# Values stationary in column halves with fp32 probabilities moving, denominators from added key tiles

**Profile.** How to read it: one execution, slowest core, us unless ns; L and a number is a source line. 1 busy time by engine, 2 the same in 40 slices (tenths; PEclk the granted TensorE clock), 3 DMA queues, 4 the chain that set the end, 5 groups by cost and what they waited for, 6 DMA issues and landing times.

```text
span 662.2 us, 15839 instructions
## 1 busy us (share of the span) xinstructions
PE 620.0 (94%) x6616; PEld 444.3 (67%) x6616; DVE 525.9 (79%) x958; ACT 522.5 (79%) x636; POOL 322.9 (49%) x419
## 2 busy tenths in 40 slices
PE   8988999999999999999999999999999998999985
PEld 6555566587666767667675776767676686778684
DVE  5968796987887978886989769879787779682986
ACT  4968888888888789887888978887898876887741
POOL 2643153554637546256555637366462356342643
PEclk9979999999999999999999999999999999999997
DMA  4000010000001000010000100010000100010001
GB/s 147 1 17 1 0 34 2 1 1 17 2 1 34 17 1 3 1 33 18 1 2 1 33 2 1 1 31 4 2 1 1 34 1 2 1 34 1 2 2 48
DMA packets 14736, 8.94 MB, mean 14 GB/s; under 512 B 705, under 2 KB 14282, under 8 KB 14666
## 3 DMA queue, kind: packets, MB, share of 16 engines
q1 hardware_dynamic: 14666, 7.94, 4.2%
HBM read 5.84 MB, written 2.10 MB: 12 GB/s over the span
## 4 chain that ended last, share of the span: by engine, by line
PE 59%; ACT 31%; DVE 4%; issue 4%; POOL 2%; POOLq 0%; ACTq 0%; DVEq 0%
PE bank L317 15%; PE score L370 14%; ACT prob L728 10%; ACT prob L720 10%; PE acc L402 7%; PE acc L395 5%; PE bank L352 5%; PE acc L397 4%; ACT sq L704 4%; PE bank L422 4%; ACT kT L673 2%; DVE p_lo L1114 1%; ACT late L682 1%; PE score L325 1%; DVE p_hi L1112 1%
## 5 line engine op out<-in xcount | busy, mean ns | idle before, releaser
L916 POOL TENSOR_SCALAR_AFFINE_SELECT prob<-prob 128x256 f32<-128x256 f32 x128 | 64.3, 526 | 283.0 <-ACT prob L728 283.0
L720 ACT ACTIVATE prob<-score 128x768 f32<-128x768 f32 (+1 forms) x192 | 160.9, 884 | 33.5 <-PE score L370 31.5
L370 PE MATMUL score<-qT,kT 64*128 64x512 f32 (+3 forms) x1024 | 165.9, 451 | 3.0 <-issue 2.0
L728 ACT ACTIVATE prob<-prob,exp_bias 128x1792 f32<-128x1792 f32 (+1 forms) x128 | 167.2, 1361 | 0.0
L395 PE MATMUL acc<-vs,p_hi 128*128 128x65 f16 x896 | 128.3, 193 | 7.5 <-DVE og L1125 3.9
L1114 DVE TENSOR_TENSOR p_lo<-prob,p_hi 128x1792 f16<-128x1792 f32 x64 | 132.4, 2069 | 2.2
L402 PE MATMUL acc<-vs,prob 128*128 128x65 f32 x768 | 134.1, 284 | 0.0
L397 PE MATMUL acc<-vs,p_hi 128*128 128x64 f16 x896 | 128.1, 194 | 0.0
L397 PE MATMUL acc<-vs,p_lo 128*128 128x64 f16 x896 | 127.7, 193 | 0.0
L395 PE MATMUL acc<-vs,p_lo 128*128 128x65 f16 x896 | 127.5, 192 | 0.0
L370 PEld LDWEIGHTS score<-qT,kT 64*128 64x128 f32 x1024 | 85.4, 186 | 62.3 <-issue 36.2
(11 more groups left out here) (145 smaller groups left out, 875.8 us busy)
## 6 DMA issues: line engine op xcount, KB each, us to landing
xin<-in_L_attn_tokens_dram SPq DMA_DIRECT2D x8, 256.0 KB, 2.9
xres<-in_L_attn_tokens_dram SPq DMA_DIRECT2D x8, 256.0 KB, 3.2
out_dram<-res SPq DMA_DIRECT2D x7, 256.0 KB, 2.4
prob<-in_L_attn_Wkv_dram SPq DMA_DIRECT2D x2, 256.0 KB, 4.2
prob<-in_L_attn_Wq_dram SPq DMA_DIRECT2D x1, 384.0 KB, 4.3
w_out<-in_L_attn_Wout_dram SPq DMA_DIRECT2D x1, 256.0 KB
out_dram<-res SPq DMA_DIRECT2D x2, 128.0 KB, 1.8
late<-dft_dram SPq DMA_DIRECT2D x1, 192.0 KB
```

What stands on the lines that cost most here:

```text
L370: mm = pe.matmul(s[:, h, at:at + N - j * P], kT[i % 2][rows, j * P:(j + 1) * P], qT[i % 2][rows, g, j * P:N], start=True, stop=True)
L720: act.activation(prob[q % 3][:, at:at + 2 * w].rearrange("p (g n) -> p g n", g=2), score[(UNITS * k + u) % 2][:, :, 0:w], ACT.Tanh).then_i ...
L728: act.activation(prob[q % 3][:, part], prob[q % 3][:, part], ACT.Exp, bias=exp_bias[:, 0:1], scale=SOFTCLAMP * DH ** -0.5).then_inc(exp_do ...
L916: gp.affine_select(out=blk, in_=blk, compare_op=ALU.is_ge, fill=0.0, base=0, pattern=[[0, 2], [1, P]], channel_multiplier=-1).then_inc(mas ...
```

**Starting point.**

| what | value |
|---|---|
| time, median of 3 | 661.83 us (659.63 to 664.45) |
| profiled execution | 663.97 us, its span 662.2 us |
| TensorE (PE) busy | 620.0 us, 94% |
| VectorE (DVE) busy | 525.9 us, 79% |
| ScalarE (ACT) busy | 522.5 us, 79% |
| GpSimd (POOL) busy | 322.9 us, 49% |
| chain that ended last | PE 59%, ACT 31%, DVE 4% |
| granted TensorE clock | 0.988 of full speed |

**Reference program.**

```python
sim = jnp.einsum('bhgid,bhjd->bhgij', q, k)
sim = jnp.tanh(sim / SOFTCLAMP) * SOFTCLAMP
sim = sim * DH ** (-0.5)
sim = jnp.where(causal, neg, sim)
attn = jax.nn.softmax(sim, axis=-1)
out = jnp.einsum('bhgij,bhjd->bhid', attn, v)
out = out.transpose(0, 2, 1, 3).reshape(b, n, H * DH)
return out @ Wout
...
x = x + _layernorm(_L0_attn_ref(_layernorm(x, axis=-1), ...), axis=-1)
x = x + _layernorm(_L0_ffn_ref(_layernorm(x, axis=-1), ...), axis=-1)
```

**Modification.** The values become the stationary operand, in fp32, and the probabilities move: one matmul per head and key tile, the two heads in column halves (64 columns each) of TensorE, with the output transposed as the projection wants it. The fp16 splits of probabilities and values go. VectorE adds the probabilities of the key tiles instead, and TensorE sums them over the partitions with 32-column stationary tiles of zeros and ones (`pick[:, t]` has ones in every fourth column from t on), so that each of four rows of the result holds the denominators of one query tile. Their reciprocals go to DRAM and come back broadcast over 64 partitions. The weighting of a pair comes two pairs later in program order. Exp is one instruction without a bias, the mask three; the scaling of the value weights to fp16's range in the setup goes. The diff, cut to its core:

```diff
-P_HALF = 1792
-HALF_J = 2
+P_BUFS, S_BUFS = 4, 3
+V_BUFS = [3, 3, 3, 2]
+TILE_C = 32
...
+            def spread_den(b, i):
+                n = PAIRS * b + i
+                wait(sp, *copied(*den_use(b, i)))
+                for g in range(G):
+                    wait(sp, spread_done[g], 32 * n)
+                sp.dma_start(den_rows, rden[:]).then_inc(rden_stored, 16)
+                wait(sp, rden_stored, 16 * (n + 1))
+                for g in range(G):
+                    wait(sp, og_done, G * n + g - 1)
+                    for h in range(2):
+                        sp.dma_start(spread[g][h * DH:(h + 1) * DH, :],
+                                     den_of[g, h:h + 1, 0:N].broadcast_to([DH, N])).then_inc(spread_done[g], 16)
...
+                for i in range(PAIRS - 1):
+                    spread_den(b, i)
...
             def values(b, par, k):
-                q = UN * b + k
-                wait(pe, og_done, q)
-                wait(pe, lo_done, q + 1)
-                wait(pe, mask_done, 4 * (q + 1))
+                q, g = UN * b + k, k % G
+                wait(pe, og_done, q - 1)
+                wait(pe, mask_done, 3 * (q + 1))
                 if q == 0:
                     pe.wait_ge(m_step, 3)
                 if k == 0:
-                    wait(pe, v16_done, 2 * HALF_J * (b + 1))
-                    for t in range(HALF_J, T):
+                    for t in range(T):
                         wait(pe, *copied(*tile_use(b, t, 3)))
-                for h in range(2):
-                    head = 2 * (k // G) + h
-                    for t in range(T):
-                        o = acc[:, h, t * (DH + 1):(t + 1) * (DH + 1)]
-                        for j in range(t + 1):
-                            at = P_AT[j][h] + (t - j) * P
-                            if j < HALF_J:
-                                for part, pr in enumerate((p_hi, p_lo)):
-                                    pe.matmul(o, pr[k % 2][:, at:at + P], vs16[par][:, j, head, 0:DH + 1],
-                                              start=(j == 0 and part == 0), stop=False)
-                                    mm = pe.matmul(o[:, 0:DH], pr[k % 2][:, at:at + P],
-                                                   vs16[par][:, j, head, DH + 2:], start=False,
-                                                   stop=(j == t and part == 1))
+                for j in range(T):
+                    for h in range(2):
+                        head = 2 * (k // G) + h
+                        mm = pe.matmul(acc[h * DH:(h + 1) * DH, g, j * P:N],
+                                       vs[j][b % V_BUFS[j]][:, head * DH:(head + 1) * DH],
+                                       prob[q % P_BUFS][:, P_AT[j][h]:P_AT[j][h] + N - j * P],
+                                       start=(j == 0), stop=(j == T - 1))
+                mm.then_inc(av_done, 1)
+            def denominators(b, i):
+                q = UN * b + G * i
+                use = den_use(b, i)
+                wait(pe, sum_done, 3 * (q + G))
+                wait(pe, *vacant(*use))
+                for t in range(T):
+                    for g in range(G):
+                        for h in range(2):
+                            rows = slice((2 * g + h) * TILE_C, (2 * g + h + 1) * TILE_C)
+                            if t == 0:
+                                src = prob[(q + g) % P_BUFS][:, P_AT[0][h]:P_AT[0][h] + P]
                             else:
-                                vs = vs32[j][b % len(vs32[j])]
-                                mm = pe.matmul(o, prob[q % 3][:, at:at + P], vs[:, head, :],
-                                               start=False, stop=(j == t))
-                mm.then_inc(av_done, 1)
-            def o_transposes(b, p, tiles):
-                wait(pe, o_done, PAIRS * (p + 1))
-                for t in tiles:
-                    wait(pe, *vacant(b, "ot", t))
-                    for c in range(4):
-                        mm = pe.transpose(bank_of(b, "ot", t)[:, c * P:(c + 1) * P],
-                                          otok[:, t, c * P:(c + 1) * P], ident[:])
-                    mm.then_inc(written(b, "ot", t)[0], 1)
+                                src = p_sum[(q + g) % S_BUFS][:, h, (t - 1) * P:t * P]
+                            mm = pe.matmul(bank_of(*use)[rows, 0:P], pick[:, t, :], src, start=(t == 0),
+                                           stop=(t == T - 1))
+                mm.then_inc(written(*use)[0], 1)
             def out_project(b):
...
-                for t in (T - 2, T - 1):
-                    wait(pe, *copied(b, "ot", t))
+                wait(pe, o_done, PAIRS * b)
                 wait(pe, *vacant(b, "op"))
                 for t in range(T):
                     for c in range(4):
-                        mm = pe.matmul(bank_of(b, "op")[:, t * P:(t + 1) * P], oT[:, t, c, :], w_out[:, c, :],
+                        mm = pe.matmul(bank_of(b, "op")[:, t * P:(t + 1) * P], oT[:, c, t * P:(t + 1) * P], w_out[:, c, :],
...
-                        o_transposes(b, p, (0, 1))
+                        out_project(b)
...
+                    if i >= 1:
+                        denominators(b, i - 1)
+                    elif post:
+                        denominators(p, PAIRS - 1)
...
-            def o_copy(b, tiles):
-                for t in tiles:
-                    wait(act, *written(b, "ot", t))
-                    act.copy(oT[:, t].rearrange("p c n -> p (c n)"), bank_of(b, "ot", t)[:])\
-                       .then_inc(copied(b, "ot", t)[0], 1)
...
-                for part in (slice(0, P_HALF), slice(P_HALF, P_LEN)):
-                    act.activation(prob[q % 3][:, part], prob[q % 3][:, part], ACT.Exp, bias=exp_bias[:, 0:1],
-                                   scale=SOFTCLAMP * DH ** -0.5).then_inc(exp_done, 1)
+                act.activation(prob[q % P_BUFS][:], prob[q % P_BUFS][:], ACT.Exp, scale=SOFTCLAMP * DH ** -0.5)\
+                   .then_inc(exp_done, 1)
...
             def mask(b, k):
                 q = UN * b + k
-                pr = prob[q % 3]
+                pr = prob[q % P_BUFS]
+                wait(gp, exp_done, q + 1)
                 blocks = (pr[:, 0:1024].rearrange("p (g n) -> p g n", g=2)[:, :, 0:P],
-                          pr[:, 1024:1792].rearrange("p (g n) -> p g n", g=2)[:, :, 0:P])
-                for n, blk in enumerate(blocks):
-                    wait(gp, exp_done, 2 * q + 1)
+                          pr[:, 1024:P_LEN].rearrange("p (g n) -> p g n", g=4)[:, :, 0:P],
+                          pr[:, 1792:P_LEN].rearrange("p (g n) -> p g n", g=2)[:, :, 2 * P:])
+                for count, blk in zip((2, 4, 2), blocks):
                     gp.affine_select(out=blk, in_=blk, compare_op=ALU.is_ge, fill=0.0, base=0,
-                                     pattern=[[0, 2], [1, P]], channel_multiplier=-1).then_inc(mask_done, 1)
-                wait(gp, exp_done, 2 * q + 2)
-                for n, at in enumerate((0, 256)):
-                    blk = pr[:, P_HALF:P_LEN].rearrange("p (g n) -> p g n", g=2)[:, :, at:at + P]
-                    gp.affine_select(out=blk, in_=blk, compare_op=ALU.is_ge, fill=0.0, base=0,
-                                     pattern=[[0, 2], [1, P]], channel_multiplier=-1).then_inc(mask_done, 1)
+                                     pattern=[[0, count], [1, P]], channel_multiplier=-1).then_inc(mask_done, 1)
...
-            def halves(b, k):
+            def sums(b, k):
                 q = UN * b + k
-                wait(ve, mask_done, 4 * q + 2)
-                wait(ve, av_done, q - 1)
-                ve.tensor_copy(p_hi[k % 2][:], prob[q % 3][:, 0:P_HALF]).then_inc(hi_done, 1)
-                wait(ve, hi_done, q + 1)
-                ve.tensor_tensor(p_lo[k % 2][:], prob[q % 3][:, 0:P_HALF], p_hi[k % 2][:], ALU.subtract)\
-                  .then_inc(lo_done, 1)
-            def weigh(b, k, post):
-                q, i, g = UN * b + k, k // G, k % G
-                wait(ve, av_done, q + 1)
-                ve.reciprocal(rden[:], acc_o[:, :, :, DH]).then_inc(rden_done, 1)
-                wait(ve, rden_done, q + 1)
-                if g == 0:
-                    wait(ve, o_done, PAIRS * b + i)
-                ve.tensor_tensor(og[g][:], acc_o[:, :, :, 0:DH],
-                                 rden[:].rearrange("p g (t o) -> p g t o", o=1).broadcast_to([P, 2, T, DH]),
-                                 ALU.mult).then_inc(og_done, 1)
-                if g == 1:
-                    wait(ve, og_done, q + 1)
-                    if k == 1 and post:
-                        wait(ve, *written(b, "ot", T - 1))
-                    ve.tensor_tensor(otok[:, :, 2 * i * DH:2 * (i + 1) * DH].rearrange("p t (h d) -> p h t d", h=2),
-                                     og[0][:], og[1][:], ALU.add).then_inc(o_done, 1)
+                pr, s = prob[q % P_BUFS], p_sum[q % S_BUFS]
+                first = pr[:, 0:1024].rearrange("p (h n) -> p h n", h=2)[:, :, P:]
```

(196 more changed lines are left out.)

30 lines of the change are left out of this document (2 added, 28 removed).

**After the run.** Run time went up by 6.1%.

The changed kernel takes 704.8 us (median of 4) against 660.78 us before: ratio 1.061, 95% interval 1.055 to 1.067. It is slower, and outside the predicted range. The ratio leaves out one run of the four, 711.0 us at the lowest granted clock (0.948).

What follows compares the result with a forecast made beforehand. The prediction took TensorE as the bound, busy 620.0 of 662.2 us: 620 - 42 + 32 - 15 = 595 busy us, and with the old 42 us of gaps, slightly less at best, about 630 us, range 598 to 695.

Steps and rivals of the forecast that it cites:

- half a pair's period, 9 us, lies between; I expect it nearly hidden: Loop of denominators, reciprocal, DRAM store and broadcast load (some 5 us for both), then weighting: 9 us available, nearly hidden.
- stays off the path: VectorE loses 132.4 + 76.0 us of splitting, gains 113 us of additions, and so does not bound the kernel.
- with the old 42 us of gaps: TensorE's idle time stays at the old 42 us, slightly less at best, giving about 630 us.
- 595 us busy: TensorE's busy sum: 620, minus 42 (value product), plus 32 (denominators), minus 15 (output transposes).
- The column halves do overlap: Value product: if column halves overlap like the scores' row halves, 2.53 us per unit, 0.65 less, 42 us in all.
- Four 32-column tiles together: Denominators on TensorE: 16 matmuls of 128 columns per pair, four tiles at once, about 1.0 us, plus 32 us.
- the rival named for the slower side: Column tiles do not overlap on TensorE: 826 us busy, near 860 us; slower by over 1% was given 0.27.
- VectorE's additions: Three additions of 1536 elements per unit, at the old subtraction's 1.15 ns per element: 113 us.

**Why the prediction was wrong.**

**The main cause of the slower time is VectorE's program order.** In the changed kernel a value product needs the weighting of the unit two before it, and the weighting of a pair stands at the top of VectorE's iteration, behind a sum of squares (and at times inverse norms) for a later batch. In six places that sum of squares stood waiting for ScalarE's squares (21.3 us of TensorE's waiting), in six others VectorE was working it and the inverse norms off (12.3 us). TensorE's wait for the weighting rose from 3.9 to 38.1 us. With the weighting moved ahead of those sums, and nothing else, the kernel took 671.91 us instead of 704.8, and the wait fell to 7.3 us: 32.9 of the 44 us that the change cost. The weighting had stood behind the same sums before, at little cost (the 3.9 us): there a value product needed the weighting of the unit before, and the one placed in the middle of an iteration released the product at the top of the next; now pairs are weighed whole, at the top of the iteration, for a product of that same iteration. That the engine takes its program in order is also what the Trainium skill says (TensorE: Matmul & The Clock Gate, Architectural detail: the array is 16× 32×32, not 1× 128×128: VectorE and ScalarE are strict FIFO). The trace agrees: the weighting at 351.12 us starts as the sum of squares ends, 2.3 us after its last transfer should have landed.

**The step that failed: "half a pair's period, 9 us, lies between; I expect it nearly hidden".** The prediction set the new loop (denominators, reciprocal, a store to DRAM, a broadcast load, weighting) against the time that a pair leaves for it, as if VectorE took up the weighting when its data came. The store and the load were put at some 5 us; one store took 1.5 us and one spread 3.2 us, but the four spreads of a pair go out one behind another over 2.4 us, so that from the start of the store (341.65 us) to the last landing (about 348.8, by these durations) it was some 7 us. Even so the loop from the reciprocal's start to the start of the weighting's second half can be had in 8.3 us (648.63 to 656.91 us, where VectorE waited for the transfers alone). What was left out was the queue in front of it: at 351 us the weighting came 2.3 us behind its data, and at 81.76 us, behind a sum of squares that had waited 11.46 us, 9.5 us by the same durations. In the words of the prediction, VectorE "stays off the path"; with less work than before (450.9 us busy, 525.9 before) it went from 4% to 14% of the chain that ended last. Taking the transfer wait away alone gave 701.04 us, so the round trip, which a reader of the diff would suspect first, was not the main cause; with the order of VectorE and of ScalarE's copies mended it was worth 10.8 us (662.82 us with the wait for the transfers, 651.99 without).

**The second failed step: "with the old 42 us of gaps".** Idleness was carried over as a constant (595 and 42 give 637; the forecast of 630 took a little more off, with no number for it); it was 102.4 us. Beside the weighting, the denominators' bank turn brought a 2.06 us wait in each of five batches, because the two projection chunks ahead of it are copied out behind a 2.33 us exp. Copying them ahead of it, with the weighting first, gave 662.82 us, 9.1 us less than the weighting first alone and the time of the kernel before (661.97 us beside it): with both causes mended the change gains nothing. And a wait can cost more than its length: where TensorE had stood still for 2.91 us, the value product behind it took 3.79 us instead of 2.37. The mean granted clock fell from 0.988 to 0.958, and with the weighting first it was 0.973; of the 33.5 us between the profiled spans of the change and of that run, 23.6 were TensorE's idle time and 9.9 its busy time.

**What was right: the work itself.** TensorE was put at 595 us busy; it was 599.5 at the lower clock, and 584.2 with both orders mended, at 0.981: the work was less than predicted, and part of the agreement is luck. The column halves do overlap: 2.37 us per unit, where 2.53 was estimated from the row halves of the scores, and 4.74 us would have stood without overlap. Four 32-column tiles together took 1.07 us per pair (1.0 estimated). So the rival named for the slower side, column tiles that don't overlap, at 860 us (its 826 busy and 42 idle give 868), did not happen; the kernel became slower another way, one that had no rival of its own. The Trainium skill (TensorEngine Tiling (Array Packing), Performance Considerations) advises the swap of stationary and moving operand with column tiling for 64 columns, and the trace agrees that two such tiles run at once (2.37 us against 4.74). VectorE's additions took 2.07 us per unit (0.952 + 0.692 + 0.425), 132 us against 113 estimated, and TensorE waited 11.1 us for them ahead of the denominators.

**What stays open.** With both orders mended and no transfer wait the kernel took 651.99 us, 22 us above the 630 predicted, with 65.7 us of TensorE idle instead of 42. Of the two profiled executions, the one with both orders mended gains on the one before in the middle (ScalarE's copies of `x1T`, one per batch, are 75.1 us apart on average from batch 2 to 5, 77.8 before), is 13.9 us ahead by batch 6 and loses 9.3 of them from there to the end, 104.9 us against 95.6; there TensorE waits for the weighting up to 1.98 us at a time, and for the sums ahead of the denominators up to 3.03. No run shows what those waits are worth. How that stretch could be mended wasn't tried.

**What to carry to other kernels.**

When a change moves a result onto the loop that feeds the busiest engine, look up what stands ahead of its producer in that producer's program order, how long it takes and what it waits for; idle time of an engine off the path is free only as long as nothing urgent is queued behind it. A sum of busy times tells what a kernel could take, not what it will: gaps are to be forecast from the new order, wait by wait, and a gap on TensorE is to be priced with the slower stretch that can follow it.

**What the runs showed of the hardware.**

The same wait doesn't always cost the same. Mean granted clock (the figure ahead of "DMA share, GB/s") in stretches of the change, from the view of busy time by stretch (us, then busy and count of TensorE, its weight loads, VectorE, ScalarE, GpSimd); first around the wait that ended at 351.86 us:

```profile
343.00:348.90 5.90, 5.90 (x30) 2.38 (x28) 2.89 (x14) 2.99 (x5) 0.32 (x1) 1.00 0.29 89
348.90:351.86 2.96, 0.05 (x3) 0.01 (x1) 2.41 (x3) 2.96 (x4) 0.00 (x0) 1.00 0.00 0
351.86:355.60 3.74, 3.74 (x18) 1.56 (x18) 2.11 (x3) 1.40 (x1) 2.18 (x4) 0.61 0.02 4
```

and around the same wait two batches earlier, which ended at 190.62 us:

```profile
187.70:190.60 2.90, 0.01 (x2) 0.00 (x0) 2.38 (x3) 2.90 (x4) 0.00 (x0) 1.00 0.00 0
190.60:193.00 2.40, 2.38 (x18) 1.14 (x18) 1.25 (x2) 1.43 (x1) 0.90 (x2) 1.00 0.00 0
```

Both waits are 2.91 us behind a busy stretch. After one the value product runs at a mean clock of 0.61, so mostly at 1.2 GHz, and takes 3.79 us; after the other it runs at 2.4 GHz and takes 2.37 us. Five batches have this wait of 2.91 us; behind it the value product took 2.37, 3.60, 3.79, 3.95 and 2.37 us. That makes the price of a wait on TensorE vary by up to 1.6 us with no difference in the program.

GpSimd's masks became cheaper: 98.6 us in three instructions per unit, against 174.7 us (64.3 + 110.4) in four for the same elements. One of 128x256 took 414 ns on average, 526 and 886 ns before; the cause is not shown.
